# Adding the two halves of a block's degrees in one VectorE instruction

## The diff under test

One instruction of VectorE, `tensor_reduce`, reads both halves from PSUM and writes `deg_sb`. ScalarE's copy of the first half is gone, with its semaphore; VectorE takes over the wait for the previous block's projection, which reads `deg_sb`. The reduction stands at unit 0 of the next block's program in place of unit 1; nothing else stands between these two places. The reduction's input is viewed so that the two halves, 512 elements apart in memory, are its innermost axis.

```diff
-(ACT_SUMS, ACT_DEG, ACT_RELU, ...) = 3, 0, 11, ...
-(DVE_DEG, DVE_RESIDUAL, DVE_MSGT_LO, DVE_Q_LO) = 1, 5, 17, 20
+(ACT_SUMS, ACT_RELU, ...) = 3, 11, ...
+(DVE_DEG, DVE_RESIDUAL, DVE_MSGT_LO, DVE_Q_LO) = 0, 5, 17, 20
...
-            def copy_degrees(e):
-                act.wait_ge(deg_added, (e + 1) * DEG_OPS)
-                if e:
-                    act.wait_ge(projected, e)
-                act.activation(deg_sb[:, :], deg_ps[:, 0, :], ACT.Copy).then_inc(deg_copied, 1)
...
             def epilogue(e, k):
-                if k == ACT_DEG:
-                    copy_degrees(e)
...
             square(LAST - 1, 1)
-            copy_degrees(LAST)
             message_out(LAST - 1)
...
             def finish_degrees(b):
 
-                dve.wait_ge(deg_copied, b + 1)
-                dve.tensor_tensor(deg_sb[:, :], deg_ps[:, 1, :], deg_sb[:, :], ALU.add).then_inc(deg_done, 1)
+                dve.wait_ge(deg_added, (b + 1) * DEG_OPS)
+                if b:
+                    dve.wait_ge(projected, b)
+                dve.tensor_reduce(deg_sb[:, :], deg_ps[:, :, :].rearrange("p a w -> p w a"), mybir.AxisListType.X,
+                                  ALU.add).then_inc(deg_done, 1)
```

More of the change, by code:

```diff
@@ L71 @@
 (PE_PROJECT, PE_TURN, PE_MESSAGE, PE_MSG_TURN, PE_OWN, PE_QUERY) = 1, 9, 11, 13, 12, 17
-(ACT_SUMS, ACT_DEG, ACT_RELU, ACT_TURNED, ACT_MSG, ACT_MSG_OUT, ACT_OWN, ACT_Q_HI) = 3, 0, 11, 14, 16, 18, 19, 21
-(DVE_DEG, DVE_RESIDUAL, DVE_MSGT_LO, DVE_Q_LO) = 1, 5, 17, 20
+(ACT_SUMS, ACT_RELU, ACT_TURNED, ACT_MSG, ACT_MSG_OUT, ACT_OWN, ACT_Q_HI) = 3, 11, 14, 16, 18, 19, 21
+(DVE_DEG, DVE_RESIDUAL, DVE_MSGT_LO, DVE_Q_LO) = 0, 5, 17, 20
 POOL_RSTD = 7
@@ L210, in gnn_kernel @@
         deg_added = sem("deg_added")
-        deg_copied = sem("deg_copied")
         deg_done = sem("deg_done")
```

## What the kernel has to compute

```python
h = relu(layernorm(x))
# layer 0
inv_deg = 1.0 / (sum(adj, axis=1) + beta)
x = x + inv_deg[:, None] * (adj @ h + beta[:, None] * h) @ kernel + bias
h = relu(layernorm(x))
# layer 1
m = h @ W_msg + b_msg
gate = sigmoid((m @ W_q) @ (m @ W_k).T / sqrt(128) + gate_bias)
agg = (gate * adj * adj) @ m
x = x + layernorm(relu(concat([h, agg], 1) @ W_upd + b_upd)) * ln_gamma + ln_beta
```

## Where the time went without the edit

| | |
|---|---|
| time, median of 3 runs | 318.55 us (317.52 to 318.66) |
| profiled execution, slowest core's time | 318.75 us |
| its span, core 6 | 316.9 us |
| spans of the 8 cores | 311.5 to 316.9 us |
| TensorE busy (matmul) | 290.2 us, 92% |
| VectorE busy | 249.8 us, 79% |
| GpSimd busy | 243.1 us, 77% |
| ScalarE busy | 194.6 us, 61% |
| L829, adding a unit to the degrees | x112, 1227 ns each |
| L644, ScalarE's copy of one half | x8, median 599 ns |
| L834, VectorE's addition of the other half | x8, median 692 ns |

### Its profile

One profiled execution on the slowest core, in us unless ns is written; L12 is line 12 of the kernel. 1 busy time (PEld: TensorE's weight loads), 2 busy tenths in 40 slices (PEclk: granted clock), 3 DMA queues, 4 the chain that ended last, 5 costly groups with the idle time before them and its releaser, 6 DMA issues.

```text
span 316.9 us, 3725 instructions; the slowest of 8 cores (311.5 to 316.9 us)
## 1 busy us (share of the span) xinstructions
PE 290.2 (92%) x1185; PEld 200.6 (63%) x1185; DVE 249.8 (79%) x373; ACT 194.6 (61%) x288; POOL 243.1 (77%) x166
## 2 busy tenths in 40 slices
PE   7699889769997899999998999999999999999991
PEld 6343345537685657886686658765786668866551
DVE  1486964897989986998878986999699877994734
ACT  4355531563869564796449755896479645974631
POOL 2565860797899999997999979997999999960302
PEclk9979999979999999999999999999999999999997
DMA  7999999878599746999399929997599929950000
GB/s 166 265 394 228 343 299 352 291 265 278 190 333 382 255 157 181 300 351 363 66 274 345 388 122 228 331 349 289 161 304 369 344 75 292 337 241 0 2 0 33
DMA packets 13411, 78.76 MB, mean 249 GB/s; under 512 B 1616, under 2 KB 2256, under 8 KB 4944
## 3 DMA queue, kind: packets, MB, share of 16 engines
q1 hardware_dynamic: 11520, 72.23, 67.5%
q10 hardware_dynamic: 1872, 6.31, 7.1%
HBM read 78.27 MB, written 0.26 MB: 248 GB/s over the span
## 4 chain that ended last, share of the span: by engine, by line
PE 50%; DMA 17%; POOL 17%; DVE 7%; ACT 3%; SPq 2%; issue 2%; POOLq 0%; DVEq 0%; ACTq 0%
POOL tile_lo L1018 13%; DMA adj<-in_adj_t 10%; PE agg_ps L392 8%; PE gate_agg_ps L496 8%; PE agg_ps L388 7%; PE agg_ps L389 7%; DMA x<-in_x 7%; PE agg_ps L405 6%; DVE deg_ps L829 3%; ACT tile_hi L629 2%; DVE tile_lo L840 2%; PE scr L451 2%; PE logit_ps L388 2%; PE logit_ps L392 1%; PE logit_ps L389 1%
## 5 line engine op out<-in xcount | busy, mean ns | idle before, releaser
L1018 POOL TENSOR_TENSOR tile_lo<-adj,tile_hi 128x1024 fp32r<-128x1024 f32 x72 | 186.4, 2618 | 23.5 <-ACT tile_hi L629 23.3
L829 DVE TENSOR_TENSOR deg_ps<-deg_ps,adj 128x1024 f32<-128x1024 f32 x112 | 137.4, 1227 | 10.5 <-DMA adj<-in_adj_t 6.0
L629 ACT ACTIVATE tile_hi<-adj 128x1024 fp32r<-128x1024 f32 x92 | 95.5, 1054 | 43.4 <-DMA adj<-in_adj_t 22.9
L392 PE MATMUL agg_ps<-tile_lo,h_hi 128*128 128x512 f32 x184 | 73.4, 399 | 8.9 <-POOL tile_lo L1018 8.9
L388 PE MATMUL agg_ps<-tile_hi,h_hi 128*128 128x512 f32 x184 | 77.1, 419 | 0.7 <-ACT tile_hi L629 0.7
L405 PE MATMUL agg_ps<-adj,msg 128*128 128x512 f32 x144 | 67.7, 613 | 5.2 <-DMA adj<-in_adj_t 5.2
L389 PE MATMUL agg_ps<-tile_hi,h_lo 128*128 128x512 f32 x184 | 72.0, 391 | 0.0
L405 PEld LDWEIGHTS agg_ps<-adj,msg 128*128 128x128 f32 x144 | 27.4, 197 | 36.6 <-issue 28.3
L392 PEld LDWEIGHTS agg_ps<-tile_lo,h_hi 128*128 128x128 f32 x184 | 34.7, 189 | 19.9 <-POOL tile_lo L1018 12.8
L840 DVE TENSOR_TENSOR tile_lo<-adj,tile_hi 128x1024 fp32r<-128x1024 f32 x20 | 40.1, 2005 | 2.2 <-ACT tile_hi L629 2.1
L388 PEld LDWEIGHTS agg_ps<-tile_hi,h_hi 128*128 128x128 f32 x184 | 34.8, 189 | 9.6 <-issue 3.7
(11 more groups left out here) (114 smaller groups left out, 350.3 us busy)
## 6 DMA issues: line engine op xcount, KB each, us to landing
adj<-in_adj_t SPq DMA_DIRECT2D x66, 1024.0 KB, 10.9
gate_adj<-in_adj_t ACTq DMA_DIRECT2D x12, 512.0 KB, 10.2
x<-in_x SPq DMA_DIRECT2D x8, 256.0 KB, 14.0
w_sb<-in_weights SPq DMA_DIRECT2D x1, 320.0 KB, 16.1
out<-node_a SPq DMA_DIRECT2D x2, 128.0 KB, 1.7
rows_sb<-in_rows SPq DMA_DIRECT2D x1, 192.5 KB, 12.5
rows_sb<-in_rows SPq DMA_DIRECT2D x1, 64.0 KB, 16.6
w_sb<-in_weights SPq DMA_DIRECT2D x1, 64.0 KB, 15.5
```

Source lines behind the costliest of these rows:

```text
L392: return pe.matmul(dst, w_hi, m_lo, start=False, stop=stop)
L629: act.activation(tile_hi[:, tile_slot(unit), :, :], adj_unit(b, k), ACT.Copy).then_inc(hi_ready, 1)
L829: dve.tensor_tensor(deg_ps[:, :, :], deg_ps[:, :, :], here, ALU.add).then_inc(deg_added, 1)
L1018: pool.tensor_tensor(tile_lo[:, s, :, :], adj_unit(b, k), tile_hi[:, s, :, :].bitcast(F32), ALU.subtract).then_inc(lo_pool_ready, 1)
```

## Forecast, written ahead of the run

The prediction saw the kernel shared almost evenly (TensorE busy 92%, VectorE 79%, GpSimd 77%), with waits at block boundaries. Two boundaries at about 1 us plus 0.2 us for the last block: 318.55 - 2.2 = 316.3 us, range 313.6 to 318.9.

## On the chip

Change in run time: -0.5%.

The changed kernel took 317.37 us (median of 20 runs, 313.78 to 319.61), the kernel before, in 20 runs beside it, 318.51 us (316.67 to 320.42). The ratio is 0.995, with a 95% interval of 0.9933 to 0.9968: by the ratio, faster by 1.6 us, between 1.0 and 2.1.

What follows compares the result with a forecast made beforehand.

Steps and rivals of the forecast that it cites:

- the two outcomes that the forecast held likeliest: Whole kernel: faster by over 0.5%, chance 0.54, and within 0.5% of the time before, chance 0.36.
- two of the six boundaries as paying about 1 us each: Block boundaries: ScalarE and GpSimd start sooner, but only two of six leads reach the end, about 1 us each.
- The second term: Last block: a gain of 0.2 us, added to that of the boundaries.
- the lead is lost where data comes last: Block boundaries: where data or TensorE's use of a tile comes last, the sooner start brings nothing; no separate size.
- 0.16 us ahead per boundary: VectorE per boundary: loses a 0.69 us addition and 0.67 us hand-over, gets a 1.2 us reduction; about 0.16 us ahead.
- The prediction's strongest case against itself: VectorE: strided reduction takes 2.4 us, late additions pass on half of eight times 1.2 us; end about 321 us.

## Review

### Why the prediction was half a microsecond too hopeful

The forecast was 316.3 us, 2.2 us less than before, with a range of 313.6 to 318.9; measured were 317.37 us, by the ratio 0.995 1.6 us less (1.0 to 2.1). That is a gain of 0.5%, on the border between the two outcomes that the forecast held likeliest. The 8 cores fall into the pairs 0 and 1, 2 and 3, 4 and 5, 6 and 7; below, the core of each pair that ended earlier is called the faster one and the other its partner. "Blocks" are the eight blocks of layer 0, each from TensorE's first diagonal product in it to that of the next.

**The cause was as forecast.** The prediction said that ScalarE's wait for VectorE's last addition, ahead of its copy of half the degrees, delays the next rounding and with it GpSimd, and that the change takes this away together with the copies. The wait is the main cause of the measured 1.6 us; the copies alone are not. With the wait alone put back in the changed kernel, the mean span of the eight cores was 314.4 us against 315.1 of the kernel before in the runs beside it. With only a copy of 0.57 us put back it was 312.9, and TensorE's blocks stayed at 33.2 us on three of the four faster cores. With the old kernel's copy and wait moved behind the rounding of the block's second unit, and nothing else changed, the kernel gained 2.4 us (1.6 to 3.3).

**What pays.** The prediction took two boundaries at about 1 us each. On the four faster cores there are indeed two boundaries that pay: of blocks 4 to 7, two were 0.7 and 1.8 us longer than the 33.2 us that TensorE needs, and with the change none was. The reason is GpSimd, busy 32.8 us of 33.2: it stands idle 2.05 us when it starts on a block, and TensorE feels it some 20 us later, as waits of 0.4 and 0.7 us and in matmuls that are busy 33.9 us instead of 33.2. Behind the idle time GpSimd's first subtraction took 3.26 us instead of 2.40; what that added was not measured apart, but with the wait alone put back GpSimd's idle 1.6 us undid the gain with a subtraction of the usual length.

**The step that was mis-sized.** It is "two of the six boundaries as paying about 1 us each", 2.0 us plus 0.2 for the last block. In blocks 4 to 7 the first term measured 2.5 us on the faster cores. On their partners, one of which sets the time, it was 1.1 us, and the time fell by 1.6 us instead of 2.2. The second term didn't show: from the start of block 8 to the end the faster cores took 59.0 to 59.1 us before and after. So it is partly luck that the sum came so near: 2.2 us lies between what the two kinds of cores showed in these blocks. The prediction did say that the lead is lost where data comes last, but didn't ask on which core. In the changed kernel the faster core of each pair ended at 308.5 us on average, its partner at 313.6. In the partners' blocks 4 to 7 ScalarE waited about as long for tiles before (7.5 to 12.7 us) as after (8.4 to 10.8 us). With the loads halved in both kernels, the distance in a pair fell from 5.1 to 2.4 us in the changed one, and all eight cores gained the full 2.5 us in these blocks. So late tiles take the rest of the gain; why one core of a pair gets them later stays open. The Trainium skill, in "HBM Reference", Specifications (TRN2), says that the two cores of a domain share its bandwidth. The pairing of the spans agrees with that, but no run here separates it from a core's own loads. By the page each would get about 358 GB/s with both streaming. Here the one partner read by blocks, core 3, falls behind at block averages of 271 to 286 GB/s, so the average doesn't tell whether a tile is late.

**VectorE's side.** The prediction priced the reduction at 1.2 us; it took 1.22. The Trainium skill, in "VectorE: DVE Perf Modes", the section on the TRN2 errata, has (N + 151)/0.96 ns for an fp32 addition, by estimate 1224 ns for 1024 elements. The additions of before (1227 ns) agree. But VectorE didn't come out 0.16 us ahead per boundary. It came out about 0.3 us behind: 0.53 us for the reduction and 0.45 us for the first addition of the next block, which grew from 1.28 to 1.72 us, less the 0.67 us of waiting. The prediction had kept that addition's price. At the end it cost nothing that shows: with the reduction made twice, the ratio was 0.9951 (0.9926 to 0.9976), within about 1 us of that with one.

**The other side.** The prediction's strongest case against itself had the reduction at 2.4 us, with half of the excess of eight times 1.2 us passed on to the end. The reduction took 1.22 us. Made twice, it took VectorE the 2.4 us, and none of the 4.8 us was passed on as far as the runs can tell.

### What to carry to other kernels

Where an engine's program has a wait for a slower engine, look at what stands behind it: if that feeds the engine nearly as loaded as the bottleneck, move it ahead of the wait before removing any work. Here the cost appeared 20 us after its cause, in waits of 0.4 and 0.7 us, and was found by comparing the lengths of equal blocks (33.2 us against 33.9 and 35.0), not in the list of waits. Where the slowest core sets the time, price a change on the cores that end last: here they gained 1.1 us in four blocks where the others gained 2.5.

### What the runs showed of the hardware

The first addition of a block is the only one of VectorE's additions to the degrees that reads both operands from SBUF. Where it met GpSimd's subtraction, which reads SBUF too, the one that started second took longer. Timelines of VectorE and GpSimd, core 1 after:

```profile
108.94 3.26 DVE L816 TENSOR_TENSOR deg_ps<-adj 128x1024 f32<-128x1024 f32 x1
...
106.35 8.07 POOL L1011 TENSOR_TENSOR tile_lo<-adj,tile_hi 128x1024 fp32r<-128x1024 f32 x3
```

Before, it took 1.23 us at the median. At 213.67 us on core 1 it started while GpSimd was still idle, and it was GpSimd's subtraction at 213.87 us that took 3.26 us instead of its median of 2.40. Timelines of the two engines, core 1 before:

```profile
213.67 1.23 DVE L826 TENSOR_TENSOR deg_ps<-adj 128x1024 f32<-128x1024 f32 x1
...
213.87 3.26 POOL L1018 TENSOR_TENSOR tile_lo<-adj,tile_hi 128x1024 fp32r<-128x1024 f32 x1 [2.05 <-ACT tile_hi L629]
```

The Trainium skill, in "SBUF — State Buffer", the section "SBUF: two separate sides", calls the shared port pair an exclusive lock for VectorE instructions with two SBUF inputs and GpSimd instructions that read SBUF: whoever starts first holds it. Both traces agree, with 3.26 us for whichever engine came second. So the change, by letting GpSimd start earlier, also turned the order of this meeting round: VectorE now waits where GpSimd had. Of this kind are the 1.72 us that the addition took on average after the change.

The reduction over 1024 elements in PSUM, its innermost axis stepping between the two halves 512 elements apart, took 1210 to 1226 ns on all eight cores, no more than an addition of as many elements in their order (1227 ns).
